# Two of the opening's loads are issued by ScalarE instead of SyncE in a stack of cross-attentions

## The diff under test

ScalarE's program now begins with two issues: the second half of the context, and the first part of block 0 of the weight chain. SyncE issues the rest in the order that it had. Sizes, destinations and semaphores are the same; two helpers are moved out so that either queue can call them.

```diff
@@ block
+        def load_context(queue, s):
+
+            tiles = slice(s * HALF_TILES, (s + 1) * HALF_TILES)
+            queue.dma_start(c[:, tiles, :], a["ctx"].rearrange("(t p) d -> p t d", p=P)[:, tiles, :]).then_inc(c_loaded[s], 16)
+
+        def load_half(queue, b, half):
+
+            queue.dma_start(chain_half(chain_raw, b, half),
+                            a["chain"][b].rearrange("p (k n) -> p k n", k=KT)[:, :, half * D:(half + 1) * D]
+                            ).then_inc(chain_half_loaded[b][half], 16)
+
         @block.sync
         def _(sp):
...
-            def load_half(b, half):
-                sp.dma_start(chain_half(chain_raw, b, half),
-                             a["chain"][b].rearrange("p (k n) -> p k n", k=KT)[:, :, half * D:(half + 1) * D]
-                             ).then_inc(chain_half_loaded[b][half], 16)
...
-            for s in range(2):
-                tiles = slice(s * HALF_TILES, (s + 1) * HALF_TILES)
-                sp.dma_start(c[:, tiles, :], a["ctx"].rearrange("(t p) d -> p t d", p=P)[:, tiles, :]).then_inc(c_loaded[s], 16)
+            load_context(sp, 0)
             sp.dma_start(kv_raw[:, 0:TOK], a["kv"][0][:, 0:TOK]).then_inc(first_kv_loaded[0], 16)
             sp.dma_start(columns[:, :], a["columns"]).then_inc(columns_loaded, 16)
-            load_half(0, FIRST_HALF[0])
             sp.dma_start(x[:], a["x"].rearrange("(t p) d -> p t d", p=P)).then_inc(x_loaded, 16)
-            load_half(0, 1 - FIRST_HALF[0])
+            load_half(sp, 0, 1 - FIRST_HALF[0])
             sp.dma_start(mask_bytes[:, :], a["mask"].broadcast_to([P, TOK])).then_inc(mask_loaded, 16)
-            load_half(1, FIRST_HALF[1])
+            load_half(sp, 1, FIRST_HALF[1])
             sp.dma_start(kv_raw[:, TOK:], a["kv"][0][:, TOK:]).then_inc(first_kv_loaded[1], 16)
-            load_half(1, 1 - FIRST_HALF[1])
+            load_half(sp, 1, 1 - FIRST_HALF[1])
@@ block.scalar
+            load_context(act, 1)
+            load_half(act, 0, FIRST_HALF[0])
             for s in range(2):
                 given_high_part("ctx", s, cT_hi)
             first_kv_high(0)
```

## What the kernel has to compute

```python
def L0(x, ctx):                     # 16 heads of 16 features
    a = layer_norm(ctx, gamma, beta)
    Q, K, V = x @ Wq.T, a @ Wk.T, a @ Wv.T
    attn = softmax(where(mask, Q K^T * scale, -inf))
    return x + tanh(gate) * ((attn V) @ Wo.T)
x = L0(x, ctx)
x = L1(x, ctx)    # layer_norm(x), 16 narrow heads with biases, then an MLP 256-1024-256
x = L2(x, ctx)    # attention between channels (64 x 64 tokens as channels)
x = L3(x, ctx, ctx)  # two attentions with 16 heads of 128 features and a learned
                     # key and value, K = ctx @ wk + bk, V = ctx @ wv + bv; then an MLP
```

## Baseline

| | before |
|---|---|
| median of 3 runs | 392.72 us |
| the profiled execution: its own time | 393.73 us |
| the profiled execution: span in the trace, slowest core | 392.0 us (cores 388.9 to 392.0) |
| TensorE matmul busy | 373.0 us (95%) |
| VectorE, ScalarE, GpSimd busy | 238.2, 241.9, 123.2 us |
| all DMA over the span | 31.37 MB, mean 80 GB/s |
| chain that ended last, by engine | PE 62%, issue 18%, ACT 5%, DVE 5%, POOL 5%, DMA 4% |
| of that chain, the loads of `kv_raw` | 4% |

### One profiled run, no edit

How to read it: one execution, slowest core, us unless ns; L and a number is a source line. 1 busy time by engine, 2 the same in 40 slices (tenths; PEclk the granted TensorE clock), 3 DMA queues, 4 the chain that set the end, 5 groups by cost and what they waited for, 6 DMA issues and landing times.

```text
span 392.0 us, 8397 instructions; the slowest of 8 cores (388.9 to 392.0 us)
## 1 busy us (share of the span) xinstructions
PE 373.0 (95%) x3232; PEld 332.2 (85%) x3232; DVE 238.2 (61%) x498; ACT 241.9 (62%) x459; POOL 123.2 (31%) x149
## 2 busy tenths in 40 slices
PE   6989998998999998899999999999999999999997
PEld 4888797887899875688999899899879999989997
DVE  7578677667784687644556244374737565576742
ACT  4677844657677867536856536657347665486763
POOL 2264735372224405117514144414403111111020
PEclk9999999999999999999999999999999999999999
DMA  7448243121131532101154020433000212011101
GB/s 190 134 109 245 95 133 109 28 81 55 39 117 55 170 134 82 54 2 33 52 187 161 28 82 2 160 110 110 1 2 7 85 58 71 2 56 56 54 2 54
DMA packets 10391, 31.37 MB, mean 80 GB/s; under 512 B 1328, under 2 KB 4208, under 8 KB 10352
## 3 DMA queue, kind: packets, MB, share of 16 engines
q1 hardware_dynamic: 10352, 30.83, 25.1%
HBM read 29.26 MB, written 0.52 MB: 76 GB/s over the span
## 4 chain that ended last, share of the span: by engine, by line
PE 62%; issue 18%; ACT 5%; DVE 5%; POOL 5%; DMA 4%; SPq 0%; POOLq 0%; ACTq 0%
PE bank L524 33%; PE bank L943 7%; PE bank L780 6%; PE bank L925 4%; DMA kv_raw<-in_kv 4%; PE bank L903 2%; POOL probs_wide L1893 2%; PE bank L499 2%; PE bank L680 2%; PE bank L915 1%; ACT q_block L1124 1%; PE bank L660 1%; PE bank L836 1%; POOL rstd L1822 1%; DVE row_max L1645 1%
## 5 line engine op out<-in xcount | busy, mean ns | idle before, releaser
L1893 POOL TENSOR_TENSOR probs_wide<-exp_wide,inv_sum 128x256 f32<-128x256 f32 x32 | 19.6, 613 | 114.0 <-DVE inv_sum L1704 114.0
L1846 POOL TENSOR_TENSOR kv_lo<-kv_raw,kv_hi 128x512 fp32r<-128x512 f32 x21 | 29.5, 1426 | 36.7 <-ACT kv_hi L1064 34.5
L1406 DVE TENSOR_TENSOR chain_lo<-chain_raw,chain_hi 128x1024 fp32r<-128x1024 f32 x26 | 32.9, 1273 | 12.9 <-ACT chain_hi L1058 12.9
L524 PE MATMUL bank<-xT_hi,chain_hi 128*128 128x256 f32 (+1 forms) x148 | 39.5, 348 | 0.9 <-ACT xT_hi L1099 0.7
L524 PE MATMUL bank<-xT_lo,chain_hi 128*128 128x256 f32 (+1 forms) x148 | 36.7, 329 | 0.1
L524 PE MATMUL bank<-xT_hi,chain_lo 128*128 128x256 f32 (+1 forms) x148 | 36.4, 327 | 0.0
L1284 ACT ACTIVATE q_wide<-bank,columns 128x512 f32<-128x512 f32 x32 | 22.0, 688 | 21.9 <-PE bank L524 20.6
L1290 ACT ACTIVATE exp_wide<-exp_wide 128x260 f32<-128x260 f32 x32 | 13.3, 415 | 31.1 <-DVE exp_wide L1695 31.1
L524 PE MATMUL bank<-kv_hi,cT_hi 128*128 128x256 f32 x128 | 27.6, 297 | 2.4 <-ACT early_store L1080 2.4
L943 PE MATMUL bank<-chain_hi,head_hi 128*128 128x256 f32 x104 | 29.7, 285 | 0.0
L1710 DVE SCALAR_TENSOR_TENSOR head_lo<-bank,columns,head_hi 128x512 fp32r<-128x512 f32 x26 | 19.5, 751 | 16.4 <-ACT head_hi L1309 16.4
(11 more groups left out here) (200 smaller groups left out, 1051.7 us busy)
## 6 DMA issues: line engine op xcount, KB each, us to landing
chain_raw<-in_chain SPq DMA_DIRECT2D x26, 512.0 KB, 3.8
kv_raw<-in_kv SPq DMA_DIRECT2D x10, 768.0 KB, 5.0
contexts<-in_kv SPq DMA_DIRECT2D x5, 768.0 KB, 5.5
chain_raw<-in_chain SPq DMA_DIRECT2D x4, 256.0 KB, 7.7
v_there<-v_here SPq DMA_DIRECT2D x8, 128.0 KB, 2.3
rows<-in_rows SPq DMA_DIRECT2D x1, 640.0 KB, 9.1
contexts<-in_ctx SPq DMA_DIRECT2D x2, 256.0 KB, 3.3
x<-in_x SPq DMA_DIRECT2D x1, 512.0 KB, 7.4
```

Source lines behind the costliest of these rows:

```text
L524: mm = pe.matmul(to, stationary(left, k), moving(right, k), start=(n == 0 and k == 0), stop=(n == len(parts) - 1 and k == depth - 1))
L1406: nc.vector.tensor_tensor(chain_lo[:, at, :], chain_raw[:, b % CHAIN_RAW, :], chain_hi[:, at, :].bitcast(F32), ALU.subtract).then_inc(chai ...
L1846: nc.gpsimd.tensor_tensor(kv_lo[:, at, part], raw_of(u)[:, part], kv_hi[:, at, part].bitcast(F32), ALU.subtract).then_inc(kv_low, 1)
L1893: nc.gpsimd.tensor_tensor(probs_wide[:, h % 2, :, :], exp_wide[:, h % 2, :, 0:SEQ], inv, ALU.mult).then_inc(w_normed, 1)
```

## A guess before measuring

TensorE, busy for 95% of the span, was taken as the bound, so its first real work counted. A net 0.4 us gain at the first projection gave 392.72 - 0.4 = 392.3 us, range 391.1 to 393.2 us.

## On the chip

Run time stayed within half a per cent, up by 0.44%.

The change made the kernel a little slower: 394.31 us (median of 6 runs) against 392.64 us, a ratio of 1.0044 with a 95% interval of 1.0034 to 1.0054, so 1.67 us. The profiled execution took 394.16 us, with a span of 392.4 us on its slowest core. One caution for reading the two pages side by side: the profiled execution of the kernel before took 393.73 us, 1.1 us over its median, so the two spans (392.0 and 392.4 us) understate the difference. Over many runs the slowest core of the kernel before had a median span of 390.9 us (10 runs, made beside the first experiments), and that of the changed kernel 392.5 us (its 6 runs). That is the difference to explain.

What follows compares the result with a forecast made beforehand.

Steps and rivals of the forecast that it cites:

- unchanged flight: In the opening, the key block's transfer still lands 6.45 us after its issue, so arrival moves from 8.20 to about 7.70 us.
- ScalarE pays nothing for its issues and the later table load: In the opening, ScalarE's two issues, about 0.45 and 0.68 us, fit in its 2.77 us wait for first evictions.
- a key block 0.4 us earlier brings the first projection 0.4 us earlier: At TensorE's first projection, starting at 8.90 us: a net gain of 0.4 us expected from the key block's earlier load.
- can also come earlier: In the opening, the second context part may land earlier too, but ScalarE waits for the key block after it; no size given.
- The bound of 0.7 us: In the opening, the weight part's 256 KB at 384 GB/s delays the key block by up to 0.7 us.
- the strongest way to a loss: Just before the key block lands, the weight part takes a full engine share: block 0.2 us later, 393.1 us; no separate chance.
- most of a shift of the opening reaches the end: After the first projection, TensorE has little idle time, so most of the 0.4 us gain should reach the kernel's end.
- The sum: For the whole kernel: 392.72 us less the 0.4 us gain at the first projection gives 392.3 us.

## Afterwards

### Why the prediction was wrong

The forecast was 392.3 us, 0.4 us faster than before, from a key block that lands earlier; the kernel took 394.31 us, 1.67 us slower. The cause of the slower time is that the context lands later. In the change four loads are issued within 0.55 us (0.74 to 1.29 us), where two loads went out before. On the slowest core of the profiled execution the first context part, issued at 0.74 us in both kernels, was first used at 6.43 us; before, no core used it later than 4.08 us. How close together the first loads are issued is what matters for the time, and not which queue they are on: one load of the whole context on SyncE's queue, with nothing on ScalarE's, cost the same (ratio 1.0045, against 1.0044 for the change), while a 512-byte load on ScalarE's queue cost at most 0.2% (on three cores the second context part was used over 1 us later there, which the latest core didn't feel). The strongest evidence is a single wait. With the second context part on ScalarE at 1.17 us and the key block at 1.25 us the ratio was 1.0046; with the key block held to 1.60 us, and the loads behind it by 0.25 us, it was 0.9982, and the second statistics on one core came at 5.46 and not at 8.09 us.

Point by point:

- That SyncE's issue of the key block moves from 1.75 to about 1.25 us and, with an unchanged flight, brings the block earlier: right for the issue, right for the landing on half of the cores. It was issued at 1.24 us. On the four early cores it landed at 6.0 to 6.2 us, where it had landed at 7.4 to 7.9 us. On the four late ones it landed at 7.5 to 8.2 us, on three of them no earlier than on the same core before (7.1 to 8.2 us). The flight wasn't unchanged: 5.4 to 6.5 us over the cores before, 4.8 to 7.0 us after.
- That ScalarE pays nothing for its issues and the later table load: right. The table load ended at 3.22 us, long before ScalarE's first input.
- That a key block 0.4 us earlier brings the first projection 0.4 us earlier: the step that failed. The first projection waited for the context after the change, and on the latest core it started at 10.86 us, where 8.90 us was the latest before. The forecast took the context's landing as given (the second part "can also come earlier") and bounded the cost of more data in flight at the key block alone, at 0.7 us. Against the latest core before (first statistics at 4.08 us), three of the eight cores began their statistics 2.3 to 3.0 us later, a fourth 1.7 us, and the other four 0.2 to 0.8 us. The bound of 0.7 us, 256 KB at 384 GB/s, assumed that a load delays another by the time of its own bytes; with the weight part alone issued at 0.74 us the second context part was used 2.3 to 3.7 us later on every core.
- A second limit was missed. Even with the first part on time, the first projection starts about 3.75 us behind the first statistics at the earliest (statistics, deviation, scaling, turning), as it did on every core of the changed kernel; 3.61 us was the shortest in any kernel here. With the earlier starts of before (3.57 to 4.08 us) that is 7.3 to 7.8 us, against 7.84 to 8.90 us measured. So about 0.3 to 1.5 us could be gained by core, whatever the key block does. The kernel with the second context part on ScalarE at 1.17 us and the key block at 1.60 us came near it: 7.30 to 8.15 us.
- That the weight part beside the key block is the strongest way to a loss, up to 393.1 us: the loss came, but by another way. With the second context part alone on ScalarE, and the weight part back on SyncE, the kernel took 394.20 us, all of the loss.
- That most of a shift of the opening reaches the end: right over the cores, within about 1 us on a single one. From the first `q_block` to the end took 370.8 to 371.0 us after and 370.8 to 371.6 us before. The slowest core's span grew from 390.9 to 392.5 us in the medians of the runs, 1.6 of the 1.67 us; the latest first projection came 1.96 us later.
- The sum was made from one core. The time is that of the slowest of eight, and the change spread the cores apart: the first projection started between 7.84 and 8.90 us before, between 8.08 and 10.86 us after. The four cores that weren't late ended at 390.0 to 390.6 us and would have shown nearly no loss.

The Trainium skill, "DMA: Bandwidth & Descriptors", section "Issuing engines are not separate DMA queues", says that loads from different engines run on the same 16 DMA engines and interleave, and that issuing from several engines at once "will only save the time on the sequencer it takes to initiate the DMA". The traces agree as to the saving, which was 0.50 us of SyncE's time ahead of the key block, and show in addition what it cost here: the first load's landing, which moved from 3.6 to 6.4 us after the start of the trace between the two slowest cores.

What stays open: why one 256 KB load issued 0.35 to 0.5 us earlier delays another by 2 us and more on half of the cores. The packets' totals don't show which of the 16 engines is behind. The change itself with its loads spaced out was not tried; the run that gained had only the second context part on ScalarE. The landing times are those of one execution of each kernel.

### What to carry to other kernels

When a kernel opens with several loads, the first one's landing can be worth more than the issue time behind it (2.8 us against 0.5 us here, between the slowest cores): before moving issues to a second queue, look at what the first consumer waits for, and leave the first loads a distance of about the one they had (0.4 to 0.5 us between loads of 256 KB was good here, 0.1 us or 512 KB at once was not). Read all cores, not the slowest alone, when the change touches loads that all cores start at the same time. And work out the second-longest chain into the first dependent work before you price a shorter wait: it caps the gain.

### What was not expected of the hardware

- The late cores come one in each pair of neighbours. With the change they were 0, 3, 5 and 6; with the context as a single load again 0, 3, 5 and 6; with only the second part on ScalarE the later core of each pair was 1, 2, 4 and 6 (6.53, 6.22, 6.47, 5.33 us against 4.57, 4.32, 4.85, 4.43 us); with that part at 1.17 us, by the second statistics, 1, 3, 4 and 7 (7.86, 8.09, 7.28, 7.74 us against 6.39, 6.11, 6.58, 6.59 us). The spans of all executions bear it out. In the six of the changed kernel the two cores of a pair (0 and 1, 2 and 3, and so on) differed by 1.0 us or more in 22 of 24 cases, by 1.7 us in the median, and which of the two was the longer changed from one execution to the next; in ten of the kernel before it was 14 of 40, 0.55 us in the median. It looks as if two neighbours compete and one loses; no run with one core of a pair idle tested that.
- With ScalarE's two loads held until the first context part had landed, its first load was issued on an otherwise empty queue at 3.82 us on core 0 and moved its first packet only after 8 us, while the other queue moved its backlog.
- A new tile of 8 bytes per partition, with a 1 KB load into it, cost 0.40% (0.25% to 0.55%), nearly all of it behind the opening; a 512-byte load into a tile that existed cost 0.09% (-0.01% to 0.19%). The two differ in the tile, in the load's size and in its source. The place of the tiles behind the new one may be the cause; no run separates the three.
